# Small norm operations with an input in PSUM, and unread products on TensorE in three idle stretches

**Profiler page.** One profiled execution on the slowest core, in us unless ns is written; L12 is line 12 of the kernel. 1 busy time (PEld: TensorE's weight loads), 2 busy tenths in 40 slices (PEclk: granted clock), 3 DMA queues, 4 the chain that ended last, 5 costly groups with the idle time before them and its releaser, 6 DMA issues.

```text
span 859.4 us, 18395 instructions
## 1 busy us (share of the span) xinstructions
PE 668.5 (78%) x5073; PEld 550.0 (64%) x5074; DVE 634.7 (74%) x1880; ACT 429.4 (50%) x929; POOL 278.8 (32%) x429
## 2 busy tenths in 40 slices
PE   4877765008884577850699999999999999999993
PEld 3655554003331266740599998998988898999983
DVE  5899975599998869993467777777777777777762
ACT  2776754766876535430344444444444444444440
POOL 4465553356530005777002222222222221222211
PEclk9999987559998777665699999999999999999997
DMA  4556785631040073786201111111111111111000
GB/s 159 182 170 181 185 183 55 188 126 16 15 124 23 0 223 105 232 267 203 85 27 32 51 51 49 49 49 49 44 38 41 47 48 50 51 51 51 30 10 1
DMA packets 74262, 76.08 MB, mean 89 GB/s; under 512 B 25896, under 2 KB 67821, under 8 KB 73966
## 3 DMA queue, kind: packets, MB, share of 16 engines
q1 hardware_dynamic: 64374, 49.74, 21.2%
q0 software_dynamic: 6944, 17.01, 5.7%
q10 hardware_dynamic: 2880, 8.55, 3.2%
HBM read 52.16 MB, written 23.22 MB: 88 GB/s over the span
## 4 chain that ended last, share of the span: by engine, by line
PE 53%; DVE 22%; POOL 10%; issue 6%; DMA 6%; SPq 1%; ACT 1%; DVEq 0%; POOLq 0%; ACTq 0%
PE bank L1318 8%; PE bank L1319 8%; PE bank L1320 8%; PE bank L1337 8%; PE bank L1336 8%; PE bank L1335 8%; POOL sorted_rows L524 7%; DVE work L952 4%; DVE work L876 3%; DMA w_mem<-in_x 3%; POOL work L507 2%; PE bank L1302 2%; DVE w_mem L808 2%; DMA work<-w_mem 2%; DVE w_mem L741 1%
## 5 line engine op out<-in xcount | busy, mean ns | idle before, releaser
L721 ACT ACTIVATE work<-bank,b_s,relu_scale 128x256 f32<-128x256 f32 x312 | 159.3, 561 | 202.6 <-PE bank L1320 198.1
L533 POOL DMA_INDIRECT out<-work x78 | 86.2, 1105 | 355.9 <-DVE work L1158 335.3
L1318 PE MATMUL bank<-work,w_mem 128*128 128x256 f16 x624 | 171.1, 274 | 1.0 <-DVE work L1131 1.0
L1319 PE MATMUL bank<-work,w_mem 128*128 128x256 f16 x624 | 171.1, 274 | 0.0
L1320 PE MATMUL bank<-work,w_mem 128*128 128x256 f16 x624 | 171.1, 274 | 0.0
L1337 PE MATMUL bank<-w_mem 128*128 x624 | 170.1, 273 | 0.0
L1335 PE MATMUL bank<-w_mem 128*128 x624 | 170.1, 273 | 0.0
L1336 PE MATMUL bank<-w_mem 128*128 x624 | 170.1, 273 | 0.0
L1141 DVE CAST w_mem<-work 128x512 f16<-128x512 f32 x156 | 66.3, 425 | 117.3 <-ACT work L721 115.9
L1143 DVE TENSOR_TENSOR w_mem<-work,w_mem 128x512 f16<-128x512 f32 x156 | 108.0, 692 | 5.4
L1236 PE MATMUL bank<-w_mem,diag 128*128 128x512 f32 x128 | 69.4, 624 | 21.4 <-ACT w_mem L622 10.5
(11 more groups left out here) (215 smaller groups left out, 1240.8 us busy)
## 6 DMA issues: line engine op xcount, KB each, us to landing
work<-sorted_rows SPq DMA_DIRECT2D x39, 260.0 KB, 2.6
w_mem<-in_x SPq DMA_DIRECT2D x32, 256.0 KB, 3.2
w_mem<-in_L_ffn_W ACTq DMA_DIRECT2D x8, 1024.0 KB, 7.3
w_mem<-in_L_ffn_W SPq DMA_DIRECT2D x8, 1024.0 KB, 9.7
work<-in_x SPq DMA_DIRECT2D x6, 1024.0 KB, 6.6
w_mem<-in_ctx SPq DMA_DIRECT2D x32, 77.0 KB
b_all<-in_ctx SPq DMA_DIRECT2D x8, 308.0 KB
sorted_rows<-pad_rows SPq DMA_DIRECT2D x9, 260.0 KB, 3.2
```

The costliest lines, as they stand in the source:

```text
L533: gp.indirect_dma_start(out_rows, bass.IndirectOffsetOnAxis(ap=tile_in[:, q, t, C_ID:C_ID + 1].bitcast(I32), axis=0), y_o[:, q % OUTS, t, ...
L721: last = sc.activation(h_f[:, j, (c % 2) * TR:(c % 2 + 1) * TR], bank[1 + j][:, (c % 2) * TR:(c % 2 + 1) * TR], ACT.Relu, bias=b1_s[:, bas ...
L1318: te.matmul(to, hi, x_hi[:, u, d, :], start=(d == 0), stop=False)
L1319: te.matmul(to, hi, x_lo[:, u, d, :], start=False, stop=False)
```

**Starting point.**

| what | value |
|---|---|
| time, median of 3 executions | 861.62 us (861.01 to 864.06) |
| the profiled execution: its time / its span | 861.18 us / 859.4 us |
| TensorE (PE) busy | 668.5 us (78%) |
| VectorE (DVE) busy | 634.7 us (74%) |
| ScalarE (ACT) busy | 429.4 us (50%) |
| GpSimd (POOL) busy | 278.8 us (32%) |
| chain that ended last | PE 53%, DVE 22%, POOL 10%, issue 6%, DMA 6% |

**Computes.**

```python
def align(small, large):                       # ctx[b], layernorm(x[b])
    D = sqrt(maximum(aa + bb - 2 * small @ large.T, 0))
    R = dtw_cost(D); i_idx, j_idx, valid = backtrack(R)
    return zeros((256, 256)).at[j_idx].add(small[i_idx] * valid[:, None])

x = x + align(ctx, layernorm(x))
t = layernorm(x)                               # 8192 tokens of 256
logits = t @ Wr + br; e = argmax(logits); gate = max(softmax(logits))
h = relu(layernorm(t, ln_g, ln_b) @ W1[e] + b1[e])
x = x + (h @ W2[e] + b2[e]) * gate
```

**Patch.** In the first stage `rstd` lies in PSUM (bank 7), with two new tiles, `turned` and `turned_2`. The result of the Newton step goes to `turned`, and a new stage `keep_rstd` copies it to `rstd_2` in SBUF; the tiny operations of the norms each read at least one input from PSUM. To free bank 7, the two products `c_t x c_t` share bank 6, and TensorE waits for ScalarE's copy of the batch just before instead of the one before that. `keep_busy` issues products of 128 x 512 bf16 whose results nobody reads: 12 after 13 blocks of the path have been kept, 8 after the transposes of the path, and 50 once the seventh group (and with it the third) has been scattered.

```diff
--- before.py
+++ after.py
@@ -216,9 +216,9 @@
         stats = area(AR, AT, 6)
         mv = area(B, AT, 2)
         dev = area(AR, AT)
-        rstd = area(AR, AT)
         rstd_2 = area(B, AT)
         newton = area(AR, AT)
+        rstd, turned, turned_2 = (bank[7][:, n * AR * AT:(n + 1) * AR * AT].rearrange("p (b t) -> p b t", b=AR) for n in range(3))
         xx = area(4, AT)
         cc = area(4, 1, parts=T)
 
@@ -574,7 +574,7 @@
                 after(act, sig["x_logits_done"], b - 3)
                 act.wait_ge(sig["dist_done"], b + 1)
                 sc.activation(l_rows[:, q, :], bank[4 + u][W0:TW, 0:S], ACT.Copy).then_inc(sig["l_rows_ready"], 1)
-                sc.activation(c_logits[0:T, bass.ds(b, 1), :].rearrange("p b e -> p (b e)"), bank[6 + u][0:T, 0:E], ACT.Copy)\
+                sc.activation(c_logits[0:T, bass.ds(b, 1), :].rearrange("p b e -> p (b e)"), bank[6][0:T, u * E:(u + 1) * E], ACT.Copy)\
                     .then_inc(sig["c_logits_kept"], 1)
 
             def keep_logits(i, q):
@@ -764,31 +764,35 @@
             def newton_apply(i, q):
 
                 dve.wait_ge(sig["newton_chain"], (i * AR + q) * 3 + 3)
-                ve.scalar_tensor_tensor(out=rstd_2[:, i * AR + q, :], in0=newton[:, q, :], scalar=-3.0, in1=rstd[:, q, :], op0=ALU.add, op1=ALU.mult)\
-                    .then_inc(sig["rstd_ready"], 1)
+                ve.scalar_tensor_tensor(out=turned[:, q, :], in0=newton[:, q, :], scalar=-3.0, in1=rstd[:, q, :], op0=ALU.add, op1=ALU.mult)\
+                    .then_inc(sig["turned_ready"], 1)
+
+            def keep_rstd(i, q):
+                dve.wait_ge(sig["turned_ready"], i * AR + q + 1)
+                ve.tensor_copy(rstd_2[:, i * AR + q, :], turned[:, q, :]).then_inc(sig["rstd_ready"], 1)
 
             def norm_square(i, q):
                 b = i * AR + q
+                dve.wait_ge(sig["rstd_ready"], b + 1)
+                ve.tensor_tensor(turned_2[:, q, :], turned[:, q, :], rstd_2[:, b, :], ALU.mult).then_inc(sig["xx_squared"], 1)
+
+            def norm(i, q):
+
+                b = i * AR + q
                 after(dve, sig["dist_done"], b - 3)
-                dve.wait_ge(sig["rstd_ready"], b + 1)
-                ve.tensor_tensor(xx[:, q, :], rstd_2[:, b, :], rstd_2[:, b, :], ALU.mult).then_inc(sig["xx_squared"], 1)
-
-            def norm(i, q):
-
-                b = i * AR + q
                 dve.wait_ge(sig["xx_squared"], b + 1)
-                ve.tensor_scalar(xx[:, q, :], xx[:, q, :], -0.25 * D * EPS, float(D), ALU.mult, ALU.add).then_inc(sig["xx_ready"], 1)
+                ve.tensor_scalar(xx[:, q, :], turned_2[:, q, :], -0.25 * D * EPS, float(D), ALU.mult, ALU.add).then_inc(sig["xx_ready"], 1)
 
             def centre_router(i, q):
 
                 if isinstance(i, int) and i * AR + q == 0:
                     dve.wait_ge(sig["a_cleared"], 4)
                     dve.wait_ge(sig["small_t_done"], 1)
-                    ve.tensor_copy(small_t[:, :], bank[7][:, 384:384 + N_SMALL]).then_inc(sig["small_kept"], 1)
+                    ve.tensor_copy(small_t[:, :], bank[6][:, 384:384 + N_SMALL]).then_inc(sig["small_kept"], 1)
                     dve.wait_ge(sig["wr_sum_done"], 1)
                     for u in range(2):
                         for c in range(KD):
-                            ve.scalar_tensor_tensor(out=c_t[:, u, c, W0:TW], in0=bank[7][:, 0:E], scalar=-1.0 / D, in1=wr[:, c, :],
+                            ve.scalar_tensor_tensor(out=c_t[:, u, c, W0:TW], in0=bank[6][:, 0:E], scalar=-1.0 / D, in1=wr[:, c, :],
                                                     op0=ALU.mult, op1=ALU.add).then_inc(sig["wr_centred"], 1)
 
             def small_terms(i, q):
@@ -823,7 +827,7 @@
                     .then_inc(sig["rsq_ready"], 1)
 
             pipeline(dve, B, AR, [(2, invert), (5, square_dist), (2, newton_product), (1, moments), (2, newton_square),
-                                  (5, inverse_root), (2, newton_apply), (0, statistics),
+                                  (5, inverse_root), (2, newton_apply), (0, statistics), (2, keep_rstd),
                                   (2, normalise), (2, norm_square), (2, centre_router), (2, small_terms), (2, norm)], peel=B // AR)
             link(ve.scalar_tensor_tensor(out=spread[:, :], in0=mv.rearrange("p b t m -> p (b t) m")[:, :, 1], scalar=EPS, in1=rstd_2.rearrange("p b t -> p (b t)"),
                                          op0=ALU.add, op1=ALU.mult))
@@ -1168,11 +1172,11 @@
             pe.wait_ge(sig["ones_made"], 1)
             pe.wait_ge(sig["small_loaded"], 16 * 5)
             for c in range(KD):
-                last = te.matmul(bank[7][:, 0:E], ones_f[:, :], wr[:, c, :], start=(c == 0), stop=(c == KD - 1))
+                last = te.matmul(bank[6][:, 0:E], ones_f[:, :], wr[:, c, :], start=(c == 0), stop=(c == KD - 1))
             last.then_inc(sig["wr_sum_done"], 1)
             pe.wait_ge(sig["ident_made"], 1)
 
-            te.transpose(bank[7][:, 384:384 + N_SMALL], small_in[:, :], ident[0:N_SMALL, 0:N_SMALL]).then_inc(sig["small_t_done"], 1)
+            te.transpose(bank[6][:, 384:384 + N_SMALL], small_in[:, :], ident[0:N_SMALL, 0:N_SMALL]).then_inc(sig["small_t_done"], 1)
 
             def turn(i, q):
                 b, u = i * AR + q, q % 2
@@ -1192,7 +1196,6 @@
             def products(i, q):
                 b, u = i * AR + q, q % 2
                 after(pe, sig["d2_ready"], b - 1)
-                after(pe, sig["c_logits_kept"], b - 1)
                 if isinstance(b, int) and b == 0:
                     pe.wait_ge(sig["wr_centred"], 2 * KD)
                 pe.wait_ge(sig["ct_read"], b + 1)
@@ -1205,8 +1208,9 @@
                     te.matmul(bank[4 + u][0:T, t * P:(t + 1) * P], xx[:, q, t:t + 1].to_broadcast([P, T]), ident[:, :], start=False, stop=True,
                               skip_group_check=True)
 
+                after(pe, sig["c_logits_kept"], b)
                 for c in range(KD):
-                    last = te.matmul(bank[6 + u][0:T, 0:E], c_t[:, u, c, 0:T], c_t[:, u, c, W0:TW], start=(c == 0), stop=(c == KD - 1))
+                    last = te.matmul(bank[6][0:T, u * E:(u + 1) * E], c_t[:, u, c, 0:T], c_t[:, u, c, W0:TW], start=(c == 0), stop=(c == KD - 1))
                 last.then_inc(sig["dist_done"], 1)
 
             def turn_logits(i, q):
@@ -1246,6 +1250,13 @@
                 for j in range(CHUNKS):
                     low(n, j)
 
+            def keep_busy(to, count):
+
+                for _ in range(count):
+                    te.matmul(to[:, :], ones_h[:, :], ones_h[:, :].unsqueeze(1).to_broadcast([P, 4, P]), start=True, stop=True)
+
+            pe.wait_ge(sig["block_kept"], NCH * SEG - 3)
+            keep_busy(bank[0], 12)
             pe.wait_ge(sig["path_done"], 1)
             te.transpose(bank[7][0:T, 0:B], path_in[:, OFF:OFF + T], ident[0:B, 0:B])
             te.transpose(bank[7][0:T, B:2 * B], path_in[:, OFF + 1:OFF + 1 + T], ident[0:B, 0:B]).then_inc(sig["path_t_done"], 1)
@@ -1280,6 +1291,7 @@
                                      start=False, stop=(t == GT - 1))
                 last.then_inc(sig["rank_done"], 1)
 
+            keep_busy(bank[0], 8)
             pe.wait_ge(sig["path_read"], 1)
             pe.wait_ge(sig["normed"], 3)
             for step in range(NG + 2):
@@ -1292,6 +1304,8 @@
 
             pe.wait_ge(sig["table_ready"], 1)
             pe.wait_ge(sig["lo_kept"], 2 * E * CHUNKS)
+            pe.wait_ge(sig[f"scattered{(NG - 2) % SETS}"], GT * 16 * len(range((NG - 2) % SETS, NG, SETS)))
+            keep_busy(bank[6], 50)
 
             def turn_x(i, q):
                 k, u = i * PER + q, q % 2
```

More of the change, by code:

```diff
@@ L766, in newton_apply @@
                 dve.wait_ge(sig["newton_chain"], (i * AR + q) * 3 + 3)
-                ve.scalar_tensor_tensor(out=rstd_2[:, i * AR + q, :], in0=newton[:, q, :], scalar=-3.0, in1=rstd[:, q, :], op0=ALU.add, op1=ALU.mult)\
-                    .then_inc(sig["rstd_ready"], 1)
+                ve.scalar_tensor_tensor(out=turned[:, q, :], in0=newton[:, q, :], scalar=-3.0, in1=rstd[:, q, :], op0=ALU.add, op1=ALU.mult)\
[3 more added lines that the diff above has]
+                ve.tensor_copy(rstd_2[:, i * AR + q, :], turned[:, q, :]).then_inc(sig["rstd_ready"], 1)
             def norm_square(i, q):
                 b = i * AR + q
-                after(dve, sig["dist_done"], b - 3)
                 dve.wait_ge(sig["rstd_ready"], b + 1)
-                ve.tensor_tensor(xx[:, q, :], rstd_2[:, b, :], rstd_2[:, b, :], ALU.mult).then_inc(sig["xx_squared"], 1)
+                ve.tensor_tensor(turned_2[:, q, :], turned[:, q, :], rstd_2[:, b, :], ALU.mult).then_inc(sig["xx_squared"], 1)
             def norm(i, q):
                 b = i * AR + q
+                after(dve, sig["dist_done"], b - 3)
                 dve.wait_ge(sig["xx_squared"], b + 1)
-                ve.tensor_scalar(xx[:, q, :], xx[:, q, :], -0.25 * D * EPS, float(D), ALU.mult, ALU.add).then_inc(sig["xx_ready"], 1)
```

(1 more changed line is left out.)

**Effect.** Change in run time: -0.64%.

| | before | changed |
|---|---|---|
| median of 20 executions each | 859.88 us (855.79 to 864.06) | 853.37 us (848.44 to 861.05) |
| ratio of the times | | 0.9936, 95% interval 0.9918 to 0.9954 |
| profiled execution: its time / its span | 861.18 / 859.4 us | 859.59 / 857.8 us |

The change makes the kernel faster by 0.64%, 5.5 us with an interval of about 4.0 to 7.1 us (the two medians alone are 6.5 us apart). The profiled execution of the changed kernel is the second longest of its twenty, 6 us above the median, so its trace shows where time goes, but less of the gain than there is on average.

The account below looks back on a forecast made before the run. The prediction took VectorE to bound the norms, and TensorE's half clock to slow the starts of the moves and expert products. Gains of 7 + 2 + 2.5 = 11.5 us gave 850 us, with 844 to 857 holding it 8 times in 10.

Parts of the forecast that it names:

- 7 us from the norms: First-stage norms, about 28 to 100 us: 19 batches gain about 0.4 us each, 8 us, of which 7 are kept.
- 2 us at the start of the moves: Start of the moves, 300 us: first group's products take 6.19 us, the next 3.70; a warm clock gives about 2 us.
- 2.5 us at the start of the expert products: First expert products: half clock costs 2.2 us, first transposes 0.5 us more; 50 fillers ending near 413.5 precede transposes at 414.7.
- The stall of VectorE: Norms: three tiny operations per batch wait for GpSimd's SBUF access, 0.50 to 0.68 us; about 0.15 each with a PSUM input.
- the loop of TensorE and ScalarE: Norms: TensorE and ScalarE alternate, their own loop needing about 3.4 us a batch, against about 2.9 us for VectorE.
- loads of x already hold the last batches up: End of the norms' batches: one reason, beside TensorE's tighter coupling to ScalarE, for keeping 7 us of 8.
- The way to a longer time: Clock stays low under 50 fillers: 21 us, ending near 422, 7 late; ScalarE loop eats norms' gain: 869 us; slower: 0.04.

**Why the prediction was right in direction and range, and wrong in two of its three terms.**

The forecast was 850 us, made of 7 us from the norms, 2 us at the start of the moves and 2.5 us at the start of the expert products. The measured median is 853.37 us, 5.5 us less by the ratio (4.0 to 7.1). The direction held, and the range of 844 to 857 us held the time; the sum of 11.5 us was about twice too large. That the range held is in part its width: from the starting value of 861.62 us it allowed any gain from 4.6 to 17.6 us.

**The main cause of the measured gain** is the warm clock at the start of the moves along the path. With the fillers ahead of them the first group takes 3.69 us instead of 6.19, and GpSimd's first scatter starts 24.14 us after the transposes of the path instead of 26.78. That is 2.6 us, about half of the gain: 24.1 us in all four kernels with these fillers, 26.6 to 26.8 us in all four without. While that group runs, the granted clock is 2.4 GHz in the changed kernel and 1.2 GHz in the one before (305 to 306 us). With the fillers alone the kernel gained 2.8 us (0.7 to 4.8), the third filler included. GpSimd's scatters then follow one another in 80.0 to 80.8 us in either case, so nothing gives the 2.6 us back. This term was forecast at 2 us and was right. Whether the 12 products before the path's transposes or the 8 behind them are what it takes was not tried.

**The stall of VectorE was read rightly.** Three tiny operations per batch ended together with GpSimd operations; with one input in PSUM they last 0.14 to 0.16 us instead of 0.50 to 0.68, and a batch takes 3.36 us instead of 3.87 in the middle of the stage. The Trainium skill, page "SBUF — State Buffer", section "Who interferes with whom", says that a VectorE instruction with at most one input in SBUF, outside the modes that use both ports, does not contend with GpSimd; the trace agrees, with 0.16 us for an operation that lay wholly inside a GpSimd operation of 0.72 us. A batch was forecast at 3.4 us, set by the loop of TensorE and ScalarE, with VectorE needing 2.9 us; the batches took 3.2 to 3.5 us with VectorE busy for 3.1 us of each, so which of the two sets the pace was not settled.

**The step that failed is what the norms are worth: 7 us of 8 were kept, and 1.5 us were measured** (with the norms alone, from 3.8 us gained to 0.9 us lost). The forecast took off one microsecond "because loads of x already hold the last batches up". The lead was there at batch 26, 6.3 us, and was gone at batch 31, 0.6 us in the profiled execution and 1.6 us in the mean of four. Past the first batches VectorE waited 16.3 us for x where it had waited 7.1. From 100 to 105 us it was busy for 0.75 of 5 us while the DMA engines' share was 1.11: the last loads of x run beside the reloads and stores of the distance table and a W1 block of 1 MB, and end when these let them. The shorter batch makes this worse: a load of x is issued only when VectorE has normalised the batch four before, and that of batch 26 had 6.3 us to land before and 4.9 us after the change, while the load of the last batch took over 9 us in both kernels. Moving half of the W1 loads away made batch 31 start 4.9 us earlier without the norms and left 3.9 us of the norms' lead. So the transfers took the lead. How much of it is due to the W1 blocks and how much to the distance table was not separated, and more buffers for x were not tried. With half of the W1 loads moved away only 1.3 us arrived at the last GpSimd operation in the profiled executions, with TensorE's clock at half in the stretch before; what held those last batches was seen once and not tested. The medians of that pair are 6.1 us apart, close to the forecast's 7, but no trace shows where that arises.

**The third term, 2.5 us at the expert products, failed too.** The forecast had the filler warm the clock ahead of the first tiles' transposes and took it for granted that it stays warm. It was warm for the transposes (0.66 us instead of 1.09), but TensorE was busy for only about 1.3 of the 5.7 us between filler and first product, the granted clock fell from 2.4 to 1.2 GHz near 415 us, and was half for 6 us of dense products instead of 4.4 us. From the first product to the end the kernel took 441.9 us with the filler, and 440.8 to 441.2 us in the three kernels without it. From the last scatter to the end it was 453.5 us instead of 451.7. Of these 1.8 us lost, 1.5 stand ahead of the transposes, because the rows of the first tile landed later; the two other kernels with this filler don't show that. With the fillers but without the norms, the filler happened to end 0.9 us before the transposes instead of 2.6, and the half clock began later and lasted 3.4 us: 440.7 us, and 450.5 us from the last scatter on. With five more products in the filler and three behind each of the first two tiles' transposes the clock never fell, and it was 439.2 us and 449.2 us: 2.4 us less than before, the 2.5 us of the forecast. So the price was right, and the step that failed is the assumption that one block of products, ended before the transposes, keeps the clock warm for the first expert products. The Trainium skill, page "TensorE: Matmul & The Clock Gate", section "What's actually happening", says that the throttled state is the default and activity releases it; by that a fall is expected when activity ends, and the trace agrees (clock 0.50 from 415 us behind the thin stretch, 1.00 throughout with the gaps filled).

**The sum by what was measured**: about 1.5 us from the norms, 2.6 us at the moves, and 0 to 1 us at the expert products if the late rows of the one trace are left out, 4 to 5 us, inside the interval of 4.0 to 7.1 us. With the third filler alone taken out the kernel still gained 3.3 us (1.1 to 5.4). The times alone can't place the rest: each part's interval is about 2 us wide to either side.

**The way to a longer time** that the forecast gave was that the clock doesn't rise under the 50 products, so that they end near 422 us and hold up the tiles. They took 12.98 us, against 13 forecast, and ended at 410.17; the first transposes came 2.6 us later and waited for VectorE, not for them.

**What to carry to other kernels.**

A faster engine is worth its lead where the stage ends, not where the stall was: look at the last batches of the stage and ask which transfers stand beside each other there, and how much time a load has between the moment its buffer is free and its use. A block of products that nobody reads can warm TensorE's clock and still leave it cold for the work it was meant for, so measure the activity up to the first dense product, gaps between small products among it, and not only up to the first instruction. Where two parts of a kernel vary from execution to execution by more than the change is worth, take the time of each part from several traces, as the differences of two marks, before adding up.

**What the runs showed of the hardware that was not expected.**

- In the four kernels with the norms in PSUM, the start of batch 31 lies anywhere from 123.63 to 127.68 us and the transposes of the path from 296.50 to 301.95; in the two without them it is 127.38 and 127.55, and 300.22 and 300.76. This is one execution of each kernel; it suggests, and doesn't show, that a stage that waits for transfers is less even from execution to execution than one that waits for an engine.
- A stall that is removed can reappear at another operation: the inverse root, 77 x 256 from SBUF to SBUF, took 0.28 us in all but one batch before, and 0.59 to 0.82 us in eight batches in a row once the batches had moved against GpSimd's work. Later in the same stage it took 0.28 us again.
- A filled wait can cost more half clock than an idle one: after idling TensorE ran the expert products at 1.2 GHz for 4.4 us in the kernel before (418.22 to 422.66), and for 3.6 and 4.0 us in two others without the third filler; after a filler with a thin stretch behind it, it ran them so for 6 us (415.86 to 421.8).
